# Score rows of an attention kernel: one addition with a minimum per row, over two blocks, in place of two or three pieces and a final minimum

## The chip, the cores and the metric

The kernel runs on one core of one Trainium2 chip, in one launch. The metric is device microseconds of that core. The engines are named as the profile names them: PE (TensorE), DVE (VectorE), ACT (ScalarE), POOL (GpSimd) and SP (SyncE, which here issues all DMAs). Each engine works through its own list of instructions in order, and waits on counting semaphores that other engines raise.

## The reference, cut to what matters

```python
xn = layernorm(x)                                    # x: (4, 512, 128), 16 heads of 8
logits = einsum('bhqd,bhkd->bhqk', q, k) + einsum('bhqd,qkd->bhqk', q, embK[idx])
w = softmax(logits, axis=-1)                         # idx = clip(k - q, -64, 64) + 64
out = einsum('bhqk,bhkd->bhqd', w, v) + einsum('bhqk,qkd->bhqd', w, embV[idx])
s = out.transpose(0, 2, 1, 3).reshape(4, 512, 128) @ Wo.T + bo
g = silu(fp4_ffn(xn))                                # blockwise FP4 rounding ahead of each product
return x + s * g
```

The relative term of a logit depends on the clipped distance of key and query. Outside the band of 64 keys on either side it is the product with one of the two end rows of `embK`.

## The kernel before, in words

The work is cut into 16 **units** (4 batches of 4 query tiles of 128 queries; `qt` is the tile, 0 to 3) and each unit into 16 heads. One unit and head is a **score row** `n`, 0 to 255: a tile of 128 queries by 512 keys. All engines run the same loop over slots `n`, with fixed lags, and the order of every engine's instructions is written out by hand.

A score row passes through these steps. PE forms the scores in one of two PSUM banks `p_s` (`scores`, L1156). The end-row terms are already in them: the key stack `k_st` holds the keys with one end row added (columns 0 to 511) and with the other (columns 512 on), so tiles left of the query's tile are read from the second part. DVE subtracts from zero and adds the rest of the relative term (`partial_rows`, L899): only 256 columns around the diagonal have one, a **window** in `win`. Elsewhere zeros are added. Each piece also yields its minimum, and `row_minimum` (L919) takes the minimum over the pieces at the end of the slot, behind the other DVE work of that slot. ACT takes the exponential with that minimum as bias (`probs`, L701), two slots later; PE turns the row (`turn_probs`, L1169), four slots later; ACT copies it out (`copy_probs`, L706), five slots later; then come the products with the values and the relative values. PE's scores of row `n` wait until DVE has read row `n - 2` out of the same bank (L1162).

The window of four rows (a **group**, `g`) is made ahead: PE forms relative products (`p_r`, L1153), ACT copies them, POOL adds a step (`d_rows_of`, L565, two instructions, L571 and L574), SP writes them skewed into DRAM (`write_d`) and reads them back as `win` (`load_window`, L426), 256 columns for each of the four rows. The group of a unit's first rows comes out of POOL's slot 9 of the unit before.

Beside this run, at fixed slots of each unit, the FP4 network of that unit (quantisation steps shared by DVE and POOL: L949, L954, L959 on DVE, L550, L559, L561 on POOL; reciprocals L1027 on DVE) and the end of earlier units (L617 to L627 on POOL; `y_end`, L1017, on DVE in slot 0; the down product `p_m`, L1269, on PE in slot 1, which waits until `y_end` has read the shared bank `p_m`). In the second unit of each batch DVE also writes the next batch's values (`vv`, L893), ahead of which PE can't project the keys into `p_m` (L1130).

Of the kernel before, what the change touches and what calls it, by code (L numbers as in the profile page):

```python
# [32 lines left out]
ALU = mybir.AluOpType  # L33
# [30 lines left out]
XT = 3 * P - 1  # L64
FCH = [(0, P), (P, P), (2 * P, F - 2 * P)]
# [45 lines left out]
def build(nc, x, Wq, bq, Wk, bk, Wv, bv, Wo, bo, embK, embV, w_gate, w_up, w_down, out):  # L111
# [4 lines left out]
    with ExitStack() as ctx:  # L116
# [43 lines left out]
        win = sb("win", [P, BRING, GRP, WIN])  # L160
        lrow = sb("lrow", [P, LRING, S])
        mins = sb("mins", [P, 8, 4])
# [109 lines left out]
        v_acc = sem("partial_minima_done")  # L272
# [34 lines left out]
        def window_pieces(qt):  # L307

            if qt == 0:
                return [(P, None, 320), (0, P, P), (448, MRP, MRP)]  # L310
            if qt == QT - 1:
                return [(0, None, 256), (448, None, 64), (256, 0, 192)]
            if qt == 1:
                return [(256, None, 256), (0, 0, 256)]
            return [(0, None, 2), (128, 0, 256)]


        pieces = [len(window_pieces(qt)) for qt in range(QT)]

        def acc_before(n):  # L320
            u, h = divmod(n, NH)
            return sum(pieces[v % QT] for v in range(u)) * NH + h * pieces[u % QT]
# [10 lines left out]
        def _(sp):  # L333
# [163 lines left out]
        def _(pool):  # L497
# [77 lines left out]

            pool.wait_ge(g_band, 3)
            for g in range(DRING):
                d_rows_of(g)
# [75 lines left out]
        def _(act):  # L654
# [46 lines left out]
            def probs(n):  # L701
                act.wait_ge(v_l, n + 1)
                act.activation(lrow[:, n % LRING, :], lrow[:, n % LRING, :], ACT.Exp, bias=mins[:, n % 8, 3:4],  # L703
# [95 lines left out]
        def _(dve):  # L799
            dve.memset(p_pv[:, :], 0.0).then_inc(v_const, 1)  # L800
            dve.memset(eps[:, :], LN_EPS).then_inc(v_const, 1)

# [96 lines left out]
            def partial_rows(n):  # L899
# [3 lines left out]
                if j == 0:  # L903
                    dve.wait_ge(s_br[g % BRING], 16 * (g // BRING + 1))
                if n >= LRING:
                    dve.wait_ge(t_t, n - LRING + 1)
                tiles = p_s[n % 2][:, :].rearrange("p (t c) -> p t c", c=P)
                row_tiles = lrow[:, n % LRING, :].rearrange("p (t c) -> p t c", c=P)
                for i, (c, w, size) in enumerate(window_pieces(n // NH % QT)):
                    if size == 2:  # L910
                        src, dst = tiles[:, 0:QT:QT - 1, :], row_tiles[:, 0:QT:QT - 1, :]
                        rel = zeros[:, 0:P].unsqueeze(1).to_broadcast([P, 2, P])
                    else:
                        src, dst = p_s[n % 2][:, c:c + size], lrow[:, n % LRING, c:c + size]
                        rel = zeros[:, 0:1].to_broadcast([P, size]) if w is None else win[:, g % BRING, j, w:w + size]
# [71 lines left out]
            for n in range(SLOTS):  # L987
# [71 lines left out]
                if n < HEADS:  # L1059
                    row_minimum(n)  # L1060
# [36 lines left out]
        def _(pe):  # L1097
# [58 lines left out]
            def scores(n):  # L1156
# [165 lines left out]
```

## Time and profile before

| what | value |
|---|---|
| median of 3 runs | 527.72 us (526.45 to 532.18) |
| span of the profiled execution | 529.9 us, 2.2 above the median |
| TensorE clock, mean granted | 0.986 |
| busy PE / DVE / ACT / POOL | 428.9 / 423.5 / 381.3 / 327.3 us |
| instructions PE / DVE / ACT / POOL | 6237 / 2020 / 761 / 398 |
| DMA | 70.93 MB, mean 134 GB/s |

Of the profiled execution the span is all that is given; no time around it is shown, so sums are made against 529.9 us. The score rows start near 72 us and their exponentials end near 510 us. A group's mean in the profile is the duration of one instruction; neighbours on an engine overlap at their ends, so the distance from start to start is shorter than the duration.

### The profile page before, as it was taken

Reading aid. Unit: us, or ns where it says so; the run is one execution under the profiler, and the core shown is the slowest. Engines: PE = TensorE matmul, PEld = TensorE weight load, DVE = VectorE, ACT = ScalarE, POOL = GpSimd, SP = SyncE. Lnnn points to the kernel's source line nnn. Section 1 sums busy time; section 2 is a strip of 40 time slices with the busy share of each in tenths; the row PEclk is TensorE's granted clock in tenths of the full one; section 3 lists DMA queues with packets and bytes.
Section 4 is the critical chain, followed back from the end, with each engine's and each line's share of the span. In section 5 each row is a group of like instructions: output and inputs, shape, how many; then the busy total and the mean of one; then the engine's idle time right before and its main releaser. Section 6 shows DMA issues by size and latency. Waiting matters only on the chain.

```text
span 529.9 us, 17408 instructions
## 1 busy us (share of the span) xinstructions
PE 428.9 (81%) x6237; PEld 304.5 (57%) x6237; DVE 423.5 (80%) x2020; ACT 381.3 (72%) x761; POOL 327.3 (62%) x398
## 2 busy tenths in 40 slices
PE   1400158779989989899979899899989999999994
PEld 0200035557666756677757657576757676767672
DVE  7602966888978988989869878899879999899962
ACT  2200148778888989688969888889778989898870
POOL 8000743475766676786748585878576768585654
PEclk9999999899998999999989999999999999999998
DMA  5104865534575455427574445356754643534300
GB/s 147 16 5 133 177 168 142 180 121 140 163 179 158 127 155 156 127 88 219 151 172 131 141 135 157 100 153 184 179 140 130 181 145 114 150 111 141 107 14 17
DMA packets 98552, 70.93 MB, mean 134 GB/s; under 512 B 10338, under 2 KB 98210, under 8 KB 98466
## 3 DMA queue, kind: packets, MB, share of 16 engines
q1 hardware_dynamic: 98466, 69.82, 47.6%
q8 instruction: 50, 0.82, 0.7%
q14 instruction: 36, 0.29, 0.2%
HBM read 46.59 MB, written 23.23 MB: 132 GB/s over the span
## 4 chain that ended last, share of the span: by engine, by line
PE 45%; DMA 16%; POOL 12%; DVE 9%; issue 6%; ACT 6%; SPq 4%; POOLq 0%; ACTq 0%; DVEq 0%
PE p_t L1100 13%; PE p_pv L1192 7%; PE p_rv L1218 6%; DMA d_table<-pT 5%; DVE lrow L916 4%; DMA d_skew<-d_rows 4%; DMA win<-d_skew 4%; PE p_s L1166 4%; PE p_m L1100 3%; PE p_m L1256 3%; POOL d_rows L574 3%; PE p_s L1165 3%; ACT lrow L703 2%; POOL steps L571 2%; PE p_r L1153 2%
## 5 line engine op out<-in xcount | busy, mean ns | idle before, releaser
L703 ACT ACTIVATE lrow<-lrow,mins 128x512 f32<-128x512 f32 x256 | 186.8, 730 | 11.3 <-DVE mins L921 10.7
L1100 PE MATMUL p_t<-ident,lrow 128*128 128x128 f32 x1024 | 159.2, 278 | 13.4 <-ACT pT L711 11.1
L711 ACT ACTIVATE pT<-p_t 128x512 f32<-128x512 f32 x256 | 153.5, 600 | 2.3 <-PE p_t L1100 2.1
L1100 PEld LDWEIGHTS p_t<-ident,lrow 128*128 128x128 f32 x1024 | 118.6, 143 | 41.5 <-issue 19.2
L916 DVE CUSTOM_DVE_ANT_0 lrow<-p_s,zeros 128x256 f32<-128x256 f32 (+2 forms) x256 | 93.7, 384 | 49.4 <-PE p_s L1166 30.6
L916 DVE CUSTOM_DVE_ANT_0 lrow<-p_s,win 128x128 f32<-128x128 f32 (+2 forms) x320 | 103.4, 338 | 0.0
L571 POOL TENSOR_TENSOR steps<-band,d_rows 128x512 f32<-128x512 f32 x64 | 67.6, 1056 | 46.0 <-ACT d_rows L719 45.9
L574 POOL TENSOR_TENSOR d_rows<-d_rows,steps 128x512 f32<-128x512 f32 x64 | 82.4, 1288 | 5.0
L1166 PE MATMUL p_s<-k_st,q_st 96*128 96x512 bf16 (+3 forms) x256 | 78.6, 307 | 6.3 <-DMA k_st<-d_parts 4.8
L1192 PE MATMUL p_pv<-pT,vv 128*9 128x128 f32 x2048 | 81.5, 278 | 0.0
L1153 PE MATMUL p_r<-rel_k,q_st 96*128 96x128 bf16 x256 | 36.6, 228 | 42.5 <-DMA q_st<-d_parts 32.8
L719 ACT ACTIVATE d_rows<-p_r 128x512 f32<-128x512 f32 x64 | 38.7, 604 | 41.6 <-PE p_r L1153 33.3
L1165 PE MATMUL p_s<-k_st,q_st 96*128 96x128 bf16 (+2 forms) x192 | 53.6, 279 | 3.7 <-DVE mins L916 3.7
L1192 PEld LDWEIGHTS p_pv<-pT,vv 128*9 128x9 f32 x2048 | 43.6, 90 | 22.5 <-issue 19.8
L1153 PEld LDWEIGHTS p_r<-rel_k,q_st 96*128 96x128 bf16 x256 | 24.5, 107 | 55.6 <-issue 41.1
L916 DVE DVE_READ_ACCUMULATOR2_ANT mins<- 128x1 f32 x640 | 52.0, 81 | 0.0
L1027 DVE RECIPROCAL f_e<-f_e 128x117 f32<-128x117 f32 (+1 forms) x48 | 42.3, 881 | 0.0
L1218 PE MATMUL p_rv<-pT,rel_vl 128*32 128x64 f32 (+1 forms) x1024 | 39.7, 226 | 0.1
L550 POOL TENSOR_TENSOR f_g<-f_g,qrecip 128x352 f32<-128x352 f32 x16 | 12.6, 786 | 43.4 <-DVE qrecip L942 43.4
L1218 PE MATMUL p_rv<-pT,rel_vr 128*32 128x64 f32 (+1 forms) x1024 | 38.7, 225 | 0.0
L921 DVE TENSOR_REDUCE mins<-mins 128x1 f32<-128x3 f32 (+1 forms) x256 | 34.9, 136 | 1.9
L1166 PEld LDWEIGHTS p_s<-k_st,q_st 96*128 96x128 bf16 x256 | 25.4, 99 | 13.0 <-DMA k_st<-d_parts 5.0
(139 smaller groups left out, 691.8 us busy)
## 6 DMA issues: line engine op xcount, KB each, us to landing
win<-d_skew SPq DMA_DIRECT2D x64, 512.0 KB, 4.2
d_skew<-d_rows SPq DMA_DIRECT2D x64, 256.0 KB, 3.8
d_parts<-qk_parts SPq DMA_DIRECT2D x12, 224.0 KB, 3.0
k_st<-d_parts SPq DMA_DIRECT2D x8, 336.0 KB
k_st<-d_parts SPq DMA_DIRECT2D x8, 224.0 KB
d_parts<-qk_parts SPq DMA_DIRECT2D x12, 128.0 KB, 3.9
q_st<-d_parts SPq DMA_DIRECT2D x16, 96.0 KB
d_skew<-zeros SPq DMA_DIRECT2D x2, 512.0 KB, 9.1
```

Of the source, the lines that this page charges most:

```text
L571: pool.tensor_tensor(steps[:, :, :], band[:, :].unsqueeze(1).to_broadcast([P, GRP, P]), rows[:, :, 0:1].to_broadcast([P, GRP, P]), ALU.mul ...
L574: pool.tensor_tensor(rows, rows, steps[:, :, :], ALU.add).then_inc(g_d, 1)
L703: act.activation(lrow[:, n % LRING, :], lrow[:, n % LRING, :], ACT.Exp, bias=mins[:, n % 8, 3:4], scale=-1.0).then_inc(a_p, 1)
L711: act.activation(pT[:, n % PRING, :, :].rearrange("p a b -> p (a b)"), p_t[n % 2][:, :], ACT.Copy)\
L916: dve.tensor_tensor_reduce(dst, src, rel, -1.0, BIG, ALU.add, ALU.min, mins[:, n % 8, i:i + 1])\
L1027: dve.reciprocal(third, third).then_inc(v_f, 1)
L1100: return pe.transpose(dst, src, ident[0:rows, 0:rows])
L1153: last = pe.matmul(p_r[:, j * P:(j + 1) * P], stack(g * GRP + j), rel_k[:, :], start=True, stop=True)
L1165: pe.matmul(p_s[n % 2][:, 0:left], stack(n), k_st[:, b % 2, h // 2, S:S + left], start=True, stop=True)
L1166: pe.matmul(p_s[n % 2][:, left:S], stack(n), k_st[:, b % 2, h // 2, left:S], start=True, stop=True)\
L1192: last = pe.matmul(p_pv[32 * j:32 * j + DK + 1, gh * P:(gh + 1) * P], vv[:, b % 2, kind, h, :], pT[:, (g * GRP + j) % PRING, t, :], start= ...
L1218: last = pe.matmul(dst, tab[lo:hi, t0:t0 + 4 * DK], pT[lo:hi, s0:s0 + NH, tile, q0:q0 + 4], start=(side == 0), stop=(side == 1))
```

## The change

There is one DVE instruction for a score row. Its first operand is the whole row of 512 scores, its second operand two blocks of 256: the window, and 256 zeros that lie behind all windows in the same tensor (`win_zero`, filled once by DVE). For that the tiles of a score row are put in an order in which the two tiles with a window come first (`TILE_AT`). For the first and the last query tile the window's tiles include one that lies outside the sequence's side of the band, so a quarter of the window (64 of 256 columns) has to be zero: POOL zeroes it (`zero_edge`), and the load leaves that quarter out. The minimum is the instruction's own; `row_minimum` and its semaphore are gone, and PE waits for row `n - 2` on the semaphore of the finished row. PE forms the scores in as many products as the new order has runs of neighbouring key columns; turning the row picks each tile from its new place. The scratch for DMA is set to 4096 bytes in `kernel`.

```diff
+TILE_AT = [(3, 0, 1, 2), (0, 1, 2, 3), (1, 2, 0, 3), (2, 3, 0, 1)]
...
+        win_zero = sb("win", [P, BRING * GRP * WIN + WIN])
+        win = win_zero[:, 0:BRING * GRP * WIN].rearrange("p (b g c) -> p b g c", b=BRING, g=GRP)
...
+        def window_edge(g):
+            qt = g * GRP // NH % QT
+            return {0: (0, 64), QT - 1: (192, WIN)}.get(qt)
...
-                sp.dma_start(win[:, g % BRING, :, :], d_skew[g % SRING].rearrange("g p c -> p g c"))\
+                lo, hi = {None: (0, WIN), (0, 64): (64, WIN), (192, WIN): (0, 192)}[window_edge(g)]
+                sp.dma_start(win[:, g % BRING, :, lo:hi], d_skew[g % SRING].rearrange("g p c -> p g c")[:, :, lo:hi])\
...
+            def zero_edge(g):
+                if window_edge(g) is None:
+                    return
+                lo, hi = window_edge(g)
+                if g >= BRING:
+                    pool.wait_ge(v_l, GRP * (g - BRING + 1))
+                pool.memset(win[:, g % BRING, :, lo:hi], 0.0).then_inc(g_edge, 1)
...
             for n in range(SLOTS):
                 if n % GRP == 1 and AHEAD <= n // GRP + AHEAD - 1 < GROUPS:
                     d_rows_of(n // GRP + AHEAD - 1)
+                if n % GRP == 0 and n // GRP + 1 < GROUPS:
+                    zero_edge(n // GRP + 1)
...
-                for i, (c, w, size) in enumerate(window_pieces(n // NH % QT)):
...
-                    dve.tensor_tensor_reduce(dst, src, rel, -1.0, BIG, ALU.add, ALU.min, mins[:, n % 8, i:i + 1])\
-                       .then_inc(v_acc, 1)
-
-            def row_minimum(n):
-                dve.wait_ge(v_acc, acc_before(n + 1))
-                dve.tensor_reduce(mins[:, n % 8, 3:4], mins[:, n % 8, 0:pieces[n // NH % QT]], AX.X, ALU.min)\
-                   .then_inc(v_l, 1)
+                rel = bass.AP(flat.tensor, flat.offset + slot,
+                              [list(flat.ap[0]), [BRING * GRP * WIN - slot, 2], [1, WIN]])
+                halves = [t.rearrange("p (a c) -> p a c", c=WIN) for t in (lrow[:, n % LRING, :], p_s[n % 2][:, :])]
+                dve.tensor_tensor_reduce(halves[0], halves[1], rel, -1.0, BIG, ALU.add, ALU.min,
+                                         mins[:, n % 8:n % 8 + 1]).then_inc(v_l, 1)
...
-                    pe.wait_ge(v_acc, acc_before(n - 1))
-                left = P * qt
-                if left:
-                    pe.matmul(p_s[n % 2][:, 0:left], stack(n), k_st[:, b % 2, h // 2, S:S + left], start=True, stop=True)
-                pe.matmul(p_s[n % 2][:, left:S], stack(n), k_st[:, b % 2, h // 2, left:S], start=True, stop=True)\
-                  .then_inc(t_s, 1)
+                    pe.wait_ge(v_l, n - 1)
+                source = [t * P + (S if t < qt else 0) for t in TILE_AT[qt]]
+                starts = [i for i in range(QT) if i == 0 or source[i] != source[i - 1] + P]
+                for i, end in zip(starts, starts[1:] + [QT]):
+                    last = pe.matmul(p_s[n % 2][:, i * P:end * P], stack(n),
+                                     k_st[:, b % 2, h // 2, source[i]:source[i] + (end - i) * P], start=True, stop=True)
+                last.then_inc(t_s, 1)
```

Three places show what this does to the engines' lists. The first is DVE in slot 1 of a unit (the one at `qt` 2), where a row's pieces (`ISA lrow,mins`, each with a reading of its minimum, `ISA mins`) are followed by the slot's network steps, before:

```order
L916 ISA lrow,mins<-p_s,zeros 128x2x128
L916 ISA mins 128x1
L916 ISA lrow,mins<-p_s,win 128x256
L916 ISA mins 128x1
L949 TENSOR_SCALAR t_b<-f_g 128x352
L928 TENSOR_REDUCE amax<-xn 128x8
L1050 STREAM_TRANSPOSE relT<-p_rv 128x512
L921 TENSOR_REDUCE mins<-mins 128x1
L954 TENSOR_SCALAR t_b<-t_b 128x352
```

and in the changed kernel:

```order
L925 ISA lrow,mins<-p_s,win 128x512
L925 ISA mins 128x1
L951 TENSOR_SCALAR t_b<-f_g 128x352
L930 TENSOR_REDUCE amax<-xn 128x8
L1052 STREAM_TRANSPOSE relT<-p_rv 128x512
L956 TENSOR_SCALAR t_b<-t_b 128x352
```

The row's minimum, which ACT waits for, stood behind three network steps and now stands ahead of them; two pieces became one instruction.

The second is PE at `qt` 2, where the scores of a row stand between the relative products and the turning of an earlier row, before:

```order
L1153 MATMUL p_r<-rel_k,q_st 128x128 x2
L1165 MATMUL p_s<-k_st,q_st 128x256
L1166 MATMUL p_s<-k_st,q_st 128x256
L1100 MATMUL p_t<-ident,lrow 128x128 x4
L1218 MATMUL p_rv<-pT,rel_vl 32x16x4 x4
```

and in the changed kernel:

```order
L1153 MATMUL p_r<-rel_k,q_st 128x128 x2
L1166 MATMUL p_s<-k_st,q_st 128x128 x4
L1100 MATMUL p_t<-ident,lrow 128x128 x4
L1220 MATMUL p_rv<-pT,rel_vl 32x16x4 x4
L1220 MATMUL p_rv<-pT,rel_vr 32x16x4 x4
```

Two products of 256 columns became four of 128. At `qt` 0 one of 512 became 128 and 384; at `qt` 1 and 3 there are two, of 128 and 384, where before there were 128 and 384 or 384 and 128. Over the run that is 640 products where there were 448.

The third is POOL in slots 6 to 10 of the unit at `qt` 3 of the first batch, with the last steps of an earlier unit's attention (L623, L627), the two steps that make the next unit's first window, and a step of the network, before:

```order
L623 TENSOR_TENSOR pv_q<-pv_q,relT 128x128
L627 TENSOR_TENSOR att<-pv_q,rinv 128x128
L571 TENSOR_TENSOR steps<-band,d_rows 128x512
L574 TENSOR_TENSOR d_rows<-d_rows,steps 128x512
L608 TENSOR_TENSOR ffn_gate<-ffn_f,ffn_e 128x128
```

and in the changed kernel:

```order
L631 TENSOR_TENSOR pv_q<-pv_q,relT 128x128
L635 TENSOR_TENSOR att<-pv_q,rinv 128x128
L579 MEMSET win 128x4x64
L567 TENSOR_TENSOR steps<-band,d_rows 128x512
L570 TENSOR_TENSOR d_rows<-d_rows,steps 128x512
L616 TENSOR_TENSOR ffn_gate<-ffn_f,ffn_e 128x128
```

A zero fill now stands ahead of those two steps. There is one for each of the four groups of a unit at `qt` 0 or 3, 32 in all: in slots 0, 4 and 8 of such a unit, and in slot 12 of the unit before.

## Rows read from the trace of the kernel before

**Rows 1.** Page, part 4: shares of the chain that ended last, by engine.

```profile
...
PE 45%; DMA 16%; POOL 12%; DVE 9%; issue 6%; ACT 6%; SPq 4%; POOLq 0%; ACTq 0%; DVEq 0%
...
```

**Rows 2.** Busy time by engine in stretches; here units 6 and 13, and all 16.

```profile
...
244.10:272.40 28.30, 24.62 (x391) 18.23 (x390) 23.01 (x109) 22.46 (x46) 19.30 (x26) 1.00 0.66 174
...
435.80:461.40 25.60, 25.23 (x391) 18.25 (x390) 22.68 (x104) 22.41 (x46) 18.18 (x24) 1.00 0.44 131
...
sum 435.30, PE 402.92 PEld 289.97 DVE 376.39 ACT 366.91 POOL 293.04; mean PE 25.18 PEld 18.12 DVE 23.52 ACT 22.93 POOL 18.32
```

**Rows 3.** Waits, whole run: waiter, whom for; total us, times, longest us.

```profile
...
POOL f_g L559 <- DVE f_g L959: 16.2, 16, 1.7
...
DVE lrow L916 <- DMA win<-d_skew: 12.8, 6, 3.9
...
PE p_t L1100 <- ACT pT L711: 11.1, 22, 1.8
ACT lrow L703 <- DVE mins L921: 10.7, 15, 2.9
...
PE p_m L1269 <- DVE y_end L1017: 5.5, 4, 2.7
DVE lrow L916 <- issue: 5.1, 5, 2.8
...
PE p_m L1130 <- DVE vv L895: 3.9, 3, 1.8
PE p_s L1165 <- DVE mins L916: 3.7, 4, 2.2
...
PE p_m L1100 <- POOL xq L561: 2.8, 7, 0.7
...
```

**Rows 4.** Groups by form, VectorE row pieces: busy us, mean ns of one, idle before.

```profile
...
L916 DVE CUSTOM_DVE_ANT_0 lrow<-p_s,win 128x256 f32<-128x256 f32 x128 | 53.4, 418 | 0.0
...
L916 DVE CUSTOM_DVE_ANT_0 lrow<-p_s,zeros 128x320 f32<-128x320 f32 x64 | 31.1, 485 | 21.5 <-PE p_s L1166 15.0 <-DMA win<-d_skew 4.0 <-issue 1.7
...
L916 DVE CUSTOM_DVE_ANT_1 lrow<-p_s,zeros 128x256 f32<-128x256 f32 x64 | 26.7, 418 | 7.1 <-PE p_s L1166 6.9
...
```

**Rows 5.** Time line, VectorE: a three-piece row's start, and its next instruction; start, us.

```profile
...
200.46 0.49 DVE L916 CUSTOM_DVE_ANT_0 lrow<-p_s,zeros 128x320 f32<-128x320 f32 x1 [0.94 <-PE p_s L1166]
...
201.42 0.87 DVE L1065 TENSOR_SCALAR f_e<-f_e 128x352 f32<-128x352 f32 x1
...
```

**Rows 6.** Time line, VectorE: rows 0 and 1 of unit 6 (two pieces each).

```profile
...
241.26 0.42 DVE L916 CUSTOM_DVE_ANT_1 lrow<-p_s,zeros 128x256 f32<-128x256 f32 x1 [0.23 <-PE p_s L1166]
...
241.95 0.29 DVE L1017 TENSOR_TENSOR y_end<-p_m,bo_row 128x128 f32<-128x128 f32 x1
...
243.32 1.13 DVE L949 TENSOR_SCALAR t_b<-f_g 128x352 uint32<-128x352 uint32 x1
...
245.20 0.11 DVE L921 TENSOR_REDUCE mins<-mins 128x1 f32<-128x2 f32 x1
...
```

**Rows 7.** Time line, TensorE: relative products, then scores of a unit-5 row.

```profile
...
228.98 0.28 PE L1153 MATMUL p_r<-rel_k,q_st 96*128 96x128 bf16 x2
229.10 0.22 PE L1165 MATMUL p_s<-k_st,q_st 96*128 96x128 bf16 x1
...
229.31 0.61 PE L1100 MATMUL p_t<-ident,lrow 128*128 128x128 f32 x4
...
```

**Rows 8.** Chain of waits, 240 to 272 us: start, us, what.

```profile
...
247.92 0.94 POOL f_g L559
...
257.43 1.30 POOL d_rows L574
258.74 4.23 DMA d_skew<-d_rows
263.00 6.87 DMA win<-d_skew
...
```

**Rows 9.** Time line, GpSimd: the nearest zero fill at the start.

```profile
...
1.08 0.74 POOL L500 MEMSET pT<- 128x768 f32 x1
...
```

More of the change, by code:

```diff
@@ L271, in build @@
         t_s = sem("scores_done")
-        v_acc = sem("partial_minima_done")
+        v_zero = sem("window_zeros_ready")
+        g_edge = sem("window_edges_zeroed")
         v_l = sem("score_rows_done")
@@ L305, in job_free, with edges_before @@
                 eng.wait_ge(m_free, JOB[(name, i)])
[L307 to L322, printed above, removed]
+        def window_edge(g):
+            qt = g * GRP // NH % QT
+            return {0: (0, 64), QT - 1: (192, WIN)}.get(qt)
+        def edges_before(g):
+            return sum(window_edge(i) is not None for i in range(g))
         def rel_needs(eng, n_group):
@@ L574, in d_rows_of @@
                 pool.tensor_tensor(rows, rows, steps[:, :, :], ALU.add).then_inc(g_d, 1)
+            def zero_edge(g):
[5 more added lines that the diff above has]
+                pool.memset(win[:, g % BRING, :, lo:hi], 0.0).then_inc(g_edge, 1)
             pool.wait_ge(g_band, 3)
+            zero_edge(0)
             for g in range(DRING):
@@ L702, in probs @@
                 act.wait_ge(v_l, n + 1)
-                act.activation(lrow[:, n % LRING, :], lrow[:, n % LRING, :], ACT.Exp, bias=mins[:, n % 8, 3:4],
+                act.activation(lrow[:, n % LRING, :], lrow[:, n % LRING, :], ACT.Exp, bias=mins[:, n % 8:n % 8 + 1],
                                scale=-1.0).then_inc(a_p, 1)
@@ L801, in _ @@
             dve.memset(eps[:, :], LN_EPS).then_inc(v_const, 1)
+            dve.memset(win_zero[:, BRING * GRP * WIN:], 0.0).then_inc(v_zero, 1)
             def ln_statistics(u0, u1, done):
@@ L904, in partial_rows @@
                     dve.wait_ge(s_br[g % BRING], 16 * (g // BRING + 1))
+                    if window_edge(g) is not None:
+                        dve.wait_ge(g_edge, edges_before(g + 1))
+                if n == 0:
+                    dve.wait_ge(v_zero, 1)
                 if n >= LRING:
                     dve.wait_ge(t_t, n - LRING + 1)
-                tiles = p_s[n % 2][:, :].rearrange("p (t c) -> p t c", c=P)
-                row_tiles = lrow[:, n % LRING, :].rearrange("p (t c) -> p t c", c=P)
-                for i, (c, w, size) in enumerate(window_pieces(n // NH % QT)):
[L910 to L915, printed above, removed]
-                    dve.tensor_tensor_reduce(dst, src, rel, -1.0, BIG, ALU.add, ALU.min, mins[:, n % 8, i:i + 1])\
-                       .then_inc(v_acc, 1)
-            def row_minimum(n):
-                dve.wait_ge(v_acc, acc_before(n + 1))
-                dve.tensor_reduce(mins[:, n % 8, 3:4], mins[:, n % 8, 0:pieces[n // NH % QT]], AX.X, ALU.min)\
-                   .then_inc(v_l, 1)
+                slot = (g % BRING * GRP + j) * WIN
+                flat = win_zero[:, :]
+                rel = bass.AP(flat.tensor, flat.offset + slot,
[3 more added lines that the diff above has]
+                                         mins[:, n % 8:n % 8 + 1]).then_inc(v_l, 1)
             def quant_max(kind, u, src):
@@ L1058, in _ @@
                     dve.tensor_copy(pv_q[:, :, :], pvt[:, :, 0:DK]).then_inc(m_free, 1)
-                if n < HEADS:
-                    row_minimum(n)
                 u = due(n, 9)
@@ L1173, in turn_probs @@
                 for t in range(QT):
-                    last = turn(p_t[n % 2][:, t * P:(t + 1) * P], lrow[:, n % LRING, t * P:(t + 1) * P])
+                    i = TILE_AT[n // NH % QT].index(t)
+                    last = turn(p_t[n % 2][:, t * P:(t + 1) * P], lrow[:, n % LRING, i * P:(i + 1) * P])
                 last.then_inc(t_t, 1)
@@ L1310 @@
     from concourse.bass_utils import run_bass_kernel_spmd as _run
-    nc = _bacc.Bacc("TRN2", target_bir_lowering=False, num_devices=1)
+    nc = _bacc.Bacc("TRN2", target_bir_lowering=False, num_devices=1, dynamic_dma_scratch_size=4096)
     arrays, args = {}, []
```

3 lines of the change are left out of this document (1 added, 2 removed).

## The prediction

> **What bounds the kernel now.** I read four views, in this order. The chain of waits [rows 1] mixes all engines: PE has 45% of it, DMA 16%, POOL 12%, DVE 9%. No engine alone sets the end, so the share of busy time on DVE (80% of the span) says little about what less work on it is worth. Next come the stretches by unit [rows 2]. In unit 13, which has no projections to make for a next batch, PE is busy 25.23 of 25.60 us; nothing that DVE gives up can buy much there. In unit 6 PE is busy 24.62 of 28.30 us, so 3.7 us are lost to a wait. Over the 16 stretches PE stands idle 435.30 - 402.92 = 32.4 us. That is the whole stock from which a gain can come, save for stalls short enough to lie under the modelled tails of matmuls.
>
> The list of waits [rows 3] says whose they are. PE waits 11.1 us for ACT's copies of turned rows (22 times), and for DVE 5.5 us (`y_end`, 4 times), 3.9 us (`vv`, 3 times) and 3.7 us (a score bank, 4 times); 2.8 us go to POOL's `xq`, which follows a DVE step. DVE itself waits 12.8 us, in 6 places, for a window.
>
> Last, what lies behind the late windows is a loop through three engines, seen in unit 6. DVE starts row 0 at 241.26 us [rows 6] and the rounding step frees POOL at 247.92 us [rows 8]: 6.7 us, in which DVE hardly rests, for four score rows and the network steps between. POOL then works without a pause up to 257.43 + 1.30 = 258.73 us: 10.8 us. The skewed write takes 4.23 us and the window's load 6.87 us [rows 8], to 269.87 us, and only then can DVE start row 0 of unit 7. The loop is 28.6 us, just the length of the unit. In the other units it ends a little ahead of need. So the kernel sits near a tie: PE's own work on one side, this loop on the other.
>
> **A score row on DVE.** Pieces of 256 columns take 418 ns and of 320 columns 485 ns [rows 4], so 64 columns cost 67 ns, and 512 columns come to 418 + 4 x 67 = 686 ns. That two blocks in one operand cost no more is shown by the piece of two blocks of 128, also 418 ns [rows 4]. Neighbours overlap: two pieces of 418 ns take from 241.26 to 241.95 us, 0.69 us [rows 6], so each gives up 0.07 us, and the new row occupies 0.62 us. A row of two pieces now costs 0.69 us and a final minimum of 0.11 us [rows 6]: 0.80 us, saving 0.18 us. A row of three pieces stands from 200.46 to 201.42 us [rows 5]: 0.96 us, saving 0.34 us, or some 0.26 us where other work fills the wait ahead of the final minimum. I take 0.30 us. Over 128 rows of each kind that is 61 us of DVE's time. Hardly any of it is on the path by itself: it counts at the places below. The minimum is moved too. In slot 1 DVE is past the row's pieces at 243.32 us, but the final minimum starts at 245.20 us, behind three network steps [rows 6]; now it is ready with the row, so ACT's wait of 10.7 us for minima [rows 3] should nearly go.
>
> **Where PE's idle time shrinks.**
> 1. Unit boundaries (`y_end`, 5.5 us in 4 waits [rows 3], and the late windows). The DVE stretch of the loop holds four rows: 0.7 us less at `qt` 1 and 2, 1.2 us less at `qt` 0 and 3. A window with an edge loads a quarter less; of 6.87 us [rows 8] that is worth between 0 and 1.7 us, and I take 0.4, as most of a load of this size may be its fixed part. Against this stands the zero fill. The nearest row is 0.74 us for 768 columns [rows 9]; 256 columns lie between a third of that and all of it, and I take 0.3 us. Of a unit's fills at `qt` 0 and 3 the one in slot 4 lies in POOL's wait for the rounding step, some 1 us each time (16.2 us in 16 [rows 3]), and only the one in slot 8 is in the loop. The loop gets some 1.1 us shorter either way, so 4 waits give back about 4 us, at most 5.5 us, and the load on the queues is smaller too.
> 2. `vv` (3.9 us in 3). It stands behind four rows of its unit; 0.7 us each, more in the first, which ends a longer backlog: 2.3 us, between 0 and 3.9.
> 3. The score bank (3.7 us in 4, the longest 2.2). Part follows idle time of DVE for which the trace names no cause (5.1 us, longest 2.8 [rows 3]); half: 1.9 us, between 0 and 3.7.
> 4. `xq` (2.8 us in 7, none over 0.7). DVE's step comes 0.7 to 1.2 us earlier: 2.5 us, between 0 and 2.8.
> 5. ACT gets minima earlier. PE waits for ACT where ACT has copies for the next batch, which stay: 2 of 11.1 us, between 0 and 10.7.
>
> The sum is 12.7 us.
>
> **What is added on PE.** 192 products more, 64 at `qt` 0 and 128 at `qt` 2, each with its own load of the same weights. The columns stay 512 per row. The trace has short products in a row: two of 128 columns start 229.10 - 228.98 = 0.12 us ahead of the next, 0.06 us each, and a score row of 128 and 384 columns takes 229.31 - 229.10 = 0.21 us [rows 7]. Four of 128 then take 0.24 us at most. From below the price is zero: the row of 128 and 384 already fits its columns. From above it is a whole product of 0.06 us, or 11.5 us in all. I take 0.006 us each, 1.1 us, as a load of weights is hidden in these rows. The Trainium skill, "TensorE: Matmul & The Clock Gate", section "Back-to-back issue gap", speaks against this: it gives some 81 ns per product of 128 columns in a sustained stream, since weight load and product share the pace. By it four would take 0.32 us, an estimate, and the gain would fall to about 4 us; the 0.06 us of these rows stand against it, and the sum goes by them.
>
> The rest costs nothing on a path. The 32 fills are 10 us of POOL, which is busy 62%. DVE's new wait for a fill is met four slots ahead; POOL's wait ahead of a fill is for rows over eight slots back. SP's list keeps its length. DVE's one fill of zeros lies in the start, ahead of its first wait.
>
> **Sum.** 529.9 - 12.7 + 1.1 = 518.3 us against the profiled execution, whose span is 2.2 us above the median of 527.72 us; so **516 us**, -2.2%.
>
> **Rivals.**
> - *PE and ACT fill the gap* (chance 0.21). What DVE stops waiting for comes to wait for PE: unit 13 has 0.4 us of idle PE. Then only the four `y_end` waits shrink, and 529.9 - 4 + 1.1 - 2.2 gives 525 us. For it speaks the near tie; against it, that the waits of rows 3 name DVE.
> - *More comes free* (0.15). All of 5.5, 3.9, 3.7 and 2.8 us go, and 10.7 us of ACT's waits reach PE: 26.6 us less, 502 us. For it: the waits come late in the same units and add up. Against: the loop caps units 2, 6 and 10.
> - *Weight loads come into the open* (0.10, slower). Place: the row's products at `qt` 2 and 0 on PE. If each added product costs 0.10 us, 192 make 19.2 us, and 529.9 - 12.7 + 19.2 - 2.2 gives 534 us. It decides from 12.7 / 192 = 0.066 us on, just above the 0.06 us of a whole product in rows 7.
> - *Short products keep a slower pace* (0.05). Every 128-column product takes 0.08 us: 64 rows lose 0.11 us and 64 lose 0.02 us, 8.3 us, which gives 523 us. This is the pace that the skill's section states.
> - That the row doesn't become one instruction is excluded by its list; that it costs more than by its columns, by the piece in two blocks.
>
> **How the numbers follow.** The forecast (0.49) covers 510 to 522 us: each of the five terms at about half or one and a half. The range reaches to the rival with more (502) and to that with less (525): 502 to 526 us; it leaves out the slower case and the ends. A measurement of this kernel tells about 1% (5.3 us) from no change. Faster by more than that are the forecast and the greater gain: 0.64; within 1% the two rivals at 523 to 525 us: 0.26; slower: 0.10.
>
> **What would show it.** 256 DVE row instructions of about 0.69 us; DVE some 50 us less busy; PE's waits for `y_end`, `vv` and `xq` down to a third; ACT's wait for minima under 2 us; boundaries of unit 3 and 7 about 1 us earlier in their units; from first score product to first turning product 0.21 to 0.24 us at `qt` 2; PE's idle time in the units down from 32 to some 20 us. Wrong would be: windows landing as late as now within the unit (the loop isn't shortened by DVE), or 0.3 us and more for the four products, or waits for ACT that grow by what those for DVE lose.

## The result and the profile after

The changed kernel takes 521.07 us in the median of 4 runs (518.81 to 523.05), the kernel before in the runs beside it 527.09 us. The ratio is 0.9863 with a 95% interval of 0.9818 to 0.9908: 6 us or 1.4% faster. Forecast were 516 us, a range of 502 to 526, and faster by over 1% with a chance of 0.64. The profiled execution has a span of 520.3 us.

The page's busy times and its chain show that the work moved as described: DVE is 48.6 us less busy than the 423.5 us before, PE has 192 products more and 60% of the chain in place of 45% [rows 1].

```profile
PE 433.5 (83%) x6429; PEld 316.6 (61%) x6429; DVE 374.9 (72%) x997; ACT 379.9 (73%) x761; POOL 338.3 (65%) x430
...
PE 60%; SPq 8%; POOL 8%; ACT 8%; issue 6%; DMA 6%; DVE 4%; POOLq 0%; ACTq 0%; DVEq 0%
...
L925 DVE CUSTOM_DVE_ANT_1 lrow<-p_s,win 128x512 f32<-128x512 f32 x240 | 164.1, 684 | 97.4 <-PE p_s L1166 80.8
```

The waits of the whole run, as [rows 3]: who waits, for whom, total, times, longest. First the one of these that grew most, in the kernel before, then the changed kernel:

```profile
DVE lrow L916 <- PE p_s L1166: 37.5, 65, 2.3
```

```profile
DVE lrow L925 <- PE p_s L1166: 84.4, 120, 2.7
...
PE p_t L1100 <- ACT pT L719: 11.2, 24, 1.5
...
DVE lrow L925 <- issue: 8.7, 3, 3.3
...
ACT lrow L711 <- DVE mins L925: 5.7, 5, 2.0
DVE lrow L925 <- DMA win<-d_skew: 5.6, 3, 2.8
...
PE p_s L1166 <- DVE mins L925: 5.3, 4, 2.0
...
PE p_m L1130 <- DVE vv L904: 3.4, 3, 1.7
...
PE p_m L1271 <- DVE y_end L1019: 1.6, 2, 1.4
```

PE's wait for `y_end` fell by 3.9 us and the one for `xq` from 2.8 to 0.4 us; the one for `vv` (3.9 before) fell by 0.5, the one for ACT's copies (11.1) did not fall, and the one for a score bank (3.7) grew by 1.6. The wait that grew most is DVE's for PE's scores, from 37.5 us in 65 places to 84.4 in 120: most of what DVE gave up, it now waits for PE.

The stretches by unit, as [rows 2], show where time was gained and given back; first the kernel before, units 5, 6, 7, 10 and 11. Columns: start and end, length, busy PE (instructions), PEld, DVE, ACT, POOL, granted TensorE clock, DMA share, GB/s.

```profile
215.00:244.07 29.07, 26.99 (x401) 19.64 (x400) 25.98 (x112) 23.83 (x50) 21.87 (x25) 1.00 0.42 124
244.07:272.40 28.33, 24.66 (x391) 18.26 (x390) 23.04 (x109) 22.49 (x46) 19.33 (x26) 1.00 0.66 173
272.40:298.35 25.95, 25.61 (x388) 18.49 (x387) 23.59 (x136) 22.81 (x47) 17.81 (x23) 0.93 0.49 136
...
356.04:382.72 26.68, 24.83 (x391) 18.21 (x390) 23.93 (x109) 22.62 (x47) 19.32 (x26) 1.00 0.72 185
382.72:409.89 27.17, 24.48 (x388) 17.86 (x387) 22.66 (x135) 22.31 (x46) 17.35 (x22) 1.00 0.50 133
```

The same units of the changed kernel, and the sum over all 16:

```profile
206.31:235.26 28.95, 27.01 (x407) 19.69 (x406) 23.16 (x64) 23.71 (x49) 22.27 (x26) 1.00 0.45 132
235.26:260.50 25.24, 24.68 (x417) 19.18 (x416) 19.93 (x57) 22.40 (x46) 19.18 (x27) 1.00 0.68 175
260.50:288.31 27.81, 25.83 (x391) 19.29 (x390) 19.23 (x55) 22.51 (x46) 18.96 (x27) 0.94 0.50 128
...
345.91:370.66 24.75, 24.42 (x417) 19.16 (x416) 20.21 (x56) 22.41 (x47) 18.80 (x26) 1.00 0.71 181
370.66:400.14 29.48, 27.12 (x391) 20.06 (x390) 19.51 (x57) 22.51 (x46) 19.28 (x28) 0.88 0.47 120
...
sum 428.42, PE 402.64 PEld 298.04 DVE 325.96 ACT 363.94 POOL 301.56; mean PE 25.17 PEld 18.63 DVE 20.37 ACT 22.75 POOL 18.85
```

Unit 5 is as long as before, and so is unit 4 (28.63 and 28.65 us), with DVE some 3 us less busy in each. Units 6 and 10 gain 3.1 and 1.9 us, and units 7 and 11 give back 1.9 and 2.3 us. PE's idle time in the 16 stretches is 428.42 - 402.64 = 25.8 us, from 32.4.

The lengths of the stretches compare less simply. The last one of the kernel before goes to 510.90 us, 2.3 us past the start of its last exponential (508.53 us), with PE busy throughout; the last one of the changed kernel ends at that start (497.16 us). From the first exponential's start to the last's it is 432.9 us before and 428.4 us after, 4.5 us less: PE's idle time in between fell by 6.6 us, and its busy time grew by 2.0 us. Units 0, 2 and 15 give some 1 us each of these 4.5, units 6 and 7 together 1.2, and units 10 and 11 together take 0.4. A second profile of the kernel before (`a2_before`) has 435.9 us there, so that single profiles leave some 3 us open.

What is given back in units 7 and 11 has a place: the window of the *second* group of units 3, 7 and 11. In unit 11 its load is issued at 371.2 us and takes 5.6 us, to 376.8. DVE's row starts at 376.96 after 3.13 us that the profile puts down to "issue", and PE waits behind it. These rows are of the view of the tile `win`, the time line of DVE, the time line of PE and the stretches of 2 us around it:

```profile
L426 SPq DMA_DIRECT2D win<-d_skew x1: 370/370/370, 371.2 to 371.2; - x1
...
DMA to landing us min/median/max: 5.6/5.6/5.6
```

```profile
376.96 0.69 DVE L925 CUSTOM_DVE_ANT_1 lrow<-p_s,win 128x512 f32<-128x512 f32 x1 [3.13 <-issue]
```

```profile
377.71 0.61 PE L1166 MATMUL p_s<-k_st,q_st 96*128 96x128 bf16 x2 [2.03 <-DVE mins L925]
```

```profile
376.00:378.00 2.00, 0.28 (x2) 0.29 (x3) 1.04 (x3) 0.31 (x1) 1.92 (x2) 0.79 0.23 51
378.00:380.00 2.00, 2.00 (x26) 1.41 (x28) 1.77 (x7) 1.39 (x3) 0.69 (x3) 0.50 0.64 139
380.00:382.00 2.00, 2.00 (x20) 1.67 (x13) 0.34 (x1) 0.77 (x3) 1.92 (x3) 0.50 0.61 188
382.00:384.00 2.00, 2.00 (x30) 1.25 (x29) 1.22 (x3) 0.87 (x2) 1.76 (x6) 0.51 0.37 69
384.00:386.00 2.00, 2.00 (x23) 1.36 (x21) 0.70 (x2) 1.90 (x5) 1.92 (x2) 1.00 0.39 132
```

So a wait of PE of 2.03 us is followed by 6 us at a granted clock of 0.50, the 1.2 GHz level. The stall costs more than it lasts here: unit 11 has PE busy for 27.12 us, and for 24.33 us at a clock of 1.00 in the run with cut key loads below (`c2_kcut`). The Trainium skill, "TensorE: Matmul & The Clock Gate", section "HAM oscillation — how this bites in real kernels", tells the same of a kernel that waits for a transfer again and again: each wait is paid twice, as idle time and as a slower start after it. The trace agrees for this wait, but not for every one.

The kernel before has the same stall at the same place of unit 11. The second window's load is issued at 383.4 us and takes 5.6 us, DVE's row starts at 389.04 us, and PE waits 2.21 us (time lines of DVE and of PE, before):

```profile
389.04 0.42 DVE L916 CUSTOM_DVE_ANT_0 lrow<-p_s,zeros 128x256 f32<-128x256 f32 x1 [2.78 <-issue]
```

```profile
389.95 0.34 PE L1165 MATMUL p_s<-k_st,q_st 96*128 96x384 bf16 x1 [2.21 <-DVE mins L916]
```

There the granted clock is 1.00 in the 6 us that follow, with PE busy for 5.90 of them. No run shows why the clock fell after one of these two waits and not after the other.

What delays the window shows in SP's list (time line of SP, the same place in unit 7):

```profile
249.34 0.38 SPq L419 DMA_DIRECT2D d_skew<-d_rows  x1
...
250.31 0.34 SPq L394 DMA_DIRECT2D k_st<-d_parts  x1
254.58 0.36 SPq L426 DMA_DIRECT2D win<-d_skew  x1
254.98 1.51 SPq L394 DMA_DIRECT2D k_st<-d_parts  x1
256.59 0.38 SPq L419 DMA_DIRECT2D d_skew<-d_rows  x1
```

The first write goes out at 249.34 us and SP then stands before the window's load, which waits for that write, until 254.58. POOL had the next rows at 252.33 us (its step at 251.06 takes 1.27), but their write stands behind that load and a key load of the next batch, until 256.59.

### The profile page after: what moved, and what is told of

Same layout as the page of the kernel before. It is cut to its first block, busy times and chain, and to the rows that moved or that the text cites. A ratio compares the mean times of both kernels' runs of the same rounds, so it can differ in the third digit from the quotient of the medians.

```text
span 520.3 us, 16831 instructions
## 1 busy us (share of the span) xinstructions
PE 433.5 (83%) x6429; PEld 316.6 (61%) x6429; DVE 374.9 (72%) x997; ACT 379.9 (73%) x761; POOL 338.3 (65%) x430
## 4 chain that ended last, share of the span: by engine, by line
PE 60%; SPq 8%; POOL 8%; ACT 8%; issue 6%; DMA 6%; DVE 4%; POOLq 0%; ACTq 0%; DVEq 0%
PE p_t L1100 17%; PE p_pv L1194 10%; PE p_s L1166 9%; PE p_rv L1220 8%; PE p_m L1100 5%; PE p_m L1258 4%; ACT lrow L711 3%; SPq L366 3%; PE p_r L1153 3%; ACT pT L719 2%; POOL d_rows L570 2%; DMA win<-d_skew 2%; DMA d_skew<-d_rows 2%; PE p_m L1271 2%; DMA k_st<-d_parts 2%
## 5 line engine op out<-in xcount | busy, mean ns | idle before, releaser
L925 DVE CUSTOM_DVE_ANT_1 lrow<-p_s,win 128x512 f32<-128x512 f32 x240 | 164.1, 684 | 97.4 <-PE p_s L1166 80.8
L1100 PE MATMUL p_t<-ident,lrow 128*128 128x128 f32 x1024 | 159.5, 279 | 13.4 <-ACT pT L719 11.2
L1100 PEld LDWEIGHTS p_t<-ident,lrow 128*128 128x128 f32 x1024 | 120.4, 143 | 32.4 <-issue 16.9
L1166 PE MATMUL p_s<-k_st,q_st 96*128 96x128 bf16 (+1 forms) x640 | 101.5, 257 | 9.9 <-DVE mins L925 5.3
L1166 PEld LDWEIGHTS p_s<-k_st,q_st 96*128 96x128 bf16 x640 | 46.8, 99 | 27.6 <-issue 9.0
L1220 PEld LDWEIGHTS p_rv<-pT,rel_vl 128*32 128x32 f32 (+1 forms) x1024 | 23.5, 109 | 14.7 <-issue 13.2
L1220 PEld LDWEIGHTS p_rv<-pT,rel_vr 128*32 128x32 f32 (+1 forms) x1024 | 24.0, 109 | 10.3 <-issue 8.1
L1258 PE MATMUL p_m<-gate_up_w,xqT 128*128 128x352 f32 x64 | 27.9, 518 | 0.0
L775 ACT ACTIVATE ffn_e<-p_m 128x128 f32<-128x128 f32 x16 | 4.4, 277 | 28.4 <-PE p_m L1271 28.4
```

The source lines that it names most:

```text
L925: dve.tensor_tensor_reduce(halves[0], halves[1], rel, -1.0, BIG, ALU.add, ALU.min, mins[:, n % 8:n % 8 + 1]).then_inc(v_l, 1)
L1100: return pe.transpose(dst, src, ident[0:rows, 0:rows])
L1166: last = pe.matmul(p_s[n % 2][:, i * P:end * P], stack(n), k_st[:, b % 2, h // 2, source[i]:source[i] + (end - i) * P], start=True, stop=True)
L1220: last = pe.matmul(dst, tab[lo:hi, t0:t0 + 4 * DK], pT[lo:hi, s0:s0 + NH, tile, q0:q0 + 4], start=(side == 0), stop=(side == 1))
L1258: pe.matmul(p_m[:, 0:F], xqT[:, :], gate_up_w[:, k, :], start=True, stop=True).then_inc(m_full, 1)
```

## The experiments

Theories: **A**, the key loads of the next batch (slots 39 to 49, beside the passage from the third to the fourth unit) and SP's ordered list make the second window late, and this ate the gain; **B**, PE's own pace in the other units leaves nothing to gain there. Two parts of the change were also done alone.

**Is the start part of the gain?** The first exponential starts at 75.60 us before and at 68.78 us after. `a1_scratch` is the kernel before with only the changed kernel's scratch; `a2_before` is the kernel before again.

```diff
-    nc = _bacc.Bacc("TRN2", target_bir_lowering=False, num_devices=1)
+    nc = _bacc.Bacc("TRN2", target_bir_lowering=False, num_devices=1, dynamic_dma_scratch_size=4096)
```

> The kernel before, with the one line of the change that sets the DMA scratch to 4096 bytes, and nothing else. In the changed kernel the first score row starts at 65.30 us, in the kernel before at 72.47 us. Theory A: the scratch setting shortens the start; then the first row comes near 65 us here too, and the kernel is 4 to 7 us faster than before. Rival B: the 7.2 us are the slow start of the one profiled execution of before (its time was the highest of its runs, 532.18 against 526.3 to 527.7 us); then this kernel takes 526 to 528 us, and where its first row starts differs from run to run whatever the setting.

> The kernel before, unchanged, for a second profiled execution of it. Theory A (the setting of the DMA scratch shortens the start): the first score row starts near 72 us again. Rival B (the start differs from run to run): it starts between 65 and 72 us, and the span is shorter than 529.9 us by about as much; the score rows' part, 72.47 us to the last exponential near 510 us, stays at 437 us within 1 us.

Measured: 526.88 us for `a1_scratch`, ratio 1.0019 (0.9984 to 1.0054). Its first exponential starts at 70.88 us, that of `a2_before` at 69.79, in a span of 527.1. The scratch has no effect that shows, and the start differs by some 6 us between executions of one kernel. The expectation that the rest would then be the same within 1 us failed: from the first exponential to the end `a2_before` takes 457.3 us and the first profile 454.3. The changed kernel takes 451.5 there.

**Moving the key loads, and SP's order.** `a3_kdefer` moves them to slots 50 to 60; `a4_swap` issues the write of the next group ahead of the window's load in slot 44; `c1_kspread` puts one load beside each group (slots 40 to 60, `40 + i * 4`).

```diff
-                    if due_batch(n, 39 + i * 2):
-                        load_k(due_batch(n, 39 + i * 2), i)
+                    if due_batch(n, 50 + i * 2):
+                        load_k(due_batch(n, 50 + i * 2), i)
```

```diff
+                early = QT * NH - 20
-                if n % GRP == 2 and AHEAD < g <= GROUPS:
+                if n % (QT * NH) == early and g + 1 <= GROUPS:
+                    write_d(g - 1)
+                if n % GRP == 2 and AHEAD < g <= GROUPS and n % (QT * NH) != early + 2:
                     write_d(g - 1)
```

> The changed kernel, with the six loads of the next batch's keys on SP moved from slots 39 to 49 of a batch to slots 50 to 60, away from the passage to the third unit's successor. Theory A: the changed kernel's gain in units 6 and 10 (3.1 and 2.0 us) is given back in units 7 and 11 (1.9 and 2.3 us) because the window of the second group of these units lands late, behind SP's ordered list and the key loads; then DVE's idle times of 2.3, 3.3 and 3.1 us at those groups shrink by half or more, units 3, 7 and 11 get 1 to 2.5 us shorter each, and the whole 3 to 7 us shorter than the changed kernel. Rival B: PE and ACT set the pace there anyway; then the window lands earlier but the time stays within 1 us of the changed kernel.

> The changed kernel, with SP's order altered once per batch: in slot 44 of a batch the next group's skewed write is issued ahead of the window load of the group before, not two slots behind it, so that this write no longer stands behind the landing of the earlier write. Theory A (the late second window comes from SP's ordered list): the write goes out some 4 us earlier (in the profile of the changed kernel the rows were ready at 252.34 us and the write was issued at 256.59 us), the window of the second group of units 3, 7, 11 lands 2 to 4 us earlier, but the first group's window may land later by as much as SP then waits for the rows; net 1 to 5 us shorter than the changed kernel. Rival B (the wait only changes place, from the second group to the first, or PE sets the pace): the same time within 1 us, with DVE's idle time now at the first group of those units.

> The changed kernel, with the six loads of the next batch's keys spread from every second slot (39 to 49 of a batch) to every fourth (40 to 60), so that about one stands beside each group's window. Theory A (the key loads and the window path share the DMA engines, and six loads close together make two or three windows late by 2 to 3 us each, which also brings the granted clock of the unit down, 0.88 in unit 11): each window gets later by less than the 1 to 3 us that it lands ahead of need; units 6 and 7 together go from 53.0 to 50 to 51 us, units 10 and 11 from 54.2 to 50 to 51, the whole to 511 to 516 us. Rival B (the loads cost their time wherever they stand, as the two moves before this one showed: units 6 and 7 together took 52.7 to 54.0 us in all three orders): 519 to 522 us.

Measured: 521.06, 520.00 and 529.22 us; ratios 0.9910 (0.9876 to 0.9944), 0.9892 (0.9860 to 0.9924) and 1.0038 (1.0004 to 1.0072). Units 6 and 7 take 24.75 and 29.22 us in the first run, 27.42 and 25.31 in the second, 26.19 and 29.31 in the third; together 53.97, 52.73 and 55.50 us, and 53.05 in the changed kernel.

In `a4_swap` the stall stands at the first window again: DVE waits 10.9 us for windows in three places, and PE 6.6 us for `y_end`. The rival was right there, the wait changes its place.

In `a3_kdefer` and `c1_kspread` something else happens, which neither theory names: the last key load is issued at slot 60, and PE then waits for the keys themselves ahead of the next batch's first row. The waits of the first, then of the third run:

```profile
PE p_s L1166 <- DMA k_st<-d_parts: 12.2, 4, 4.4
```

```profile
DVE lrow L925 <- issue: 1.3, 1, 1.3
```

```profile
PE p_s L1166 <- DMA k_st<-d_parts: 11.5, 4, 4.8
```

One of the four, some 5 us long, stands at the start of every kernel here; the other three, 7.7 us in `a3_kdefer` and 6.7 us in `c1_kspread`, are new. So deferring the loads did nearly clear the late windows: DVE's waits for them fell from 14.3 us (5.6 and 8.7, above) to 1.3, and PE's wait for `y_end` is gone. What that gave went to the late keys, and the rival's time came for another reason than the rival's. `c1_kspread` pays the late keys too and keeps most of its late windows (DVE waits 12.7 us for them). My expectation that spread loads would hide failed clearly. How its 8 us against the changed kernel divide between the two is not shown, and with the last load at slot 60 it does not test the spreading by itself.

**Taking the loads' bytes away**, with every instruction and wait kept (third and fourth batch), in the changed kernel (`c2_kcut`) and in the one before (`c3_before_kcut`):

```diff
-                src = d_parts[b % 2, e::2, a:a + gn, :, S:QKCOLS].rearrange("m a d c -> (a d) m c")
+                cols = QKCOLS - S if b < 2 else 64
+                src = d_parts[b % 2, e::2, a:a + gn, :, S:S + cols].rearrange("m a d c -> (a d) m c")
-                sp.dma_start(k_st[r0:r0 + gn * DK, b % 2, :, :], src).then_inc(s_kl[b % 2], 16)
+                sp.dma_start(k_st[r0:r0 + gn * DK, b % 2, :, 0:cols], src).then_inc(s_kl[b % 2], 16)
```

> The changed kernel; the key loads of the third and fourth batch carry 64 of 896 columns (so these batches compute with other keys), with all instructions, waits and their order on SP kept. The loads of the second batch, beside units 2 and 3, are whole and serve as a control. Theory A (share of the DMA engines): units 6 and 7 together go from 53.0 to about 50 us, units 10 and 11 from 54.2 to about 50, units 2 and 3 stay at 52 to 53; the whole 5 to 8 us shorter, 513 to 516 us. Rival B (SP's ordered list, in which a window load stands ahead of the next write, whatever the loads carry): units 6, 7, 10 and 11 stay within 1 us, the whole within 2 us of 521.

> The kernel before, with the same cut of the key loads of the third and fourth batch to 64 of 896 columns (other keys). Theory A (these loads took the gain of the change): without them the kernel before gains less than the changed one, so that the two differ by 8 us or more where they differ by 5 to 6 now; this kernel takes 522 to 525 us. Rival B (the changed kernel's units at the first two query tiles stand at PE's own pace, 28.7 and 28.9 us against 28.6 and 29.1 before, and give nothing with or without the loads): both kernels gain the same 5 to 8 us, this one takes 518 to 521 us, and the difference stays at 4 to 6 us.

Measured: 514.12 us, ratio to before 0.9733 (0.9684 to 0.9781), and 520.50 us, 0.9854 (0.9808 to 0.9900). Units 6 and 7 of the changed kernel so cut, then of the kernel before so cut:

```profile
235.08:259.81 24.73, 24.41 (x417) 19.16 (x416) 20.25 (x56) 22.40 (x46) 18.78 (x26) 1.00 0.53 143
...
259.81:284.55 24.74, 24.31 (x391) 18.34 (x390) 20.59 (x57) 22.40 (x47) 19.32 (x28) 1.00 0.40 112
```

```profile
240.25:265.62 25.37, 24.39 (x391) 18.23 (x390) 23.18 (x109) 22.48 (x46) 18.57 (x25) 1.00 0.54 155
265.62:290.83 25.21, 24.35 (x388) 17.84 (x387) 23.57 (x136) 22.46 (x47) 18.06 (x24) 1.00 0.43 129
```

Two things follow. The traffic of these loads on the DMA engines costs 7 us, and not their entries in SP's list: the list was kept, and the stalls and the low clock of units 7 and 11 are gone. Units 2 and 3 of `c2_kcut`, beside which the loads stayed whole, take 52.1 us, and 52.3 in the changed kernel; DVE's wait of 3.3 us in unit 3 is still there. But the loads cost 7 us in both kernels. Without them the two differ by 6.4 us, with them by 6.0, each with some 2 to 4 us of uncertainty. So theory A names a true cost, but nothing shows that it ate the gain, and the runs are as B has it: without the loads a pair of such units gains 1.1 us from the change, and units 4 and 5 nothing (the changed kernel's windows land 1 to 6 us ahead of need there).

**PE's price alone**: `b3_split` is the kernel before with the score products cut as the change cuts them.

```diff
-                pe.matmul(p_s[n % 2][:, left:S], stack(n), k_st[:, b % 2, h // 2, left:S], start=True, stop=True)\
+                for lo, hi in [[(0, P), (P, S)], [(0, P), (P, S)], [(0, P), (P, 2 * P), (2 * P, 3 * P), (3 * P, S)],
+                               [(0, 3 * P), (3 * P, S)]][qt]:
+                    at = S + lo if lo < left else lo
...
```

> The kernel before, with PE's score products cut as the change cuts them (four of 128 columns in place of two at the third query tile, 128 and 384 in place of one of 512 at the first), 192 products more, everything else as before. By the sum of the prediction these cost 192 x 0.006 = 1.1 us, so the time stays within 2 us of the kernel before, and PE's four products take about 0.21 to 0.24 us. Rival (a product of 128 columns holds PE for some 0.08 us): 8 us slower, and the units at the third query tile 1 to 2 us longer each.

Measured: 527.87 us, ratio 1.0003 (0.9961 to 1.0044). Four products at the third query tile, each with its own load of weights, take 0.22 us in the changed kernel (a row of its chain of waits: start, us, what):

```profile
361.56 0.22 PE p_s L1166 x4
```

That is 0.055 us each. The 0.32 us, an estimate, that the Trainium skill's pace would make ("TensorE: Matmul & The Clock Gate", "Back-to-back issue gap", some 81 ns per product of 128 columns) does not show here; the measurement decides.

**The earlier minimum alone**: `b2_earlymin` is the kernel before with `row_minimum` right behind its pieces.

```diff
+                    row_minimum(n)
...
-                if n < HEADS:
-                    row_minimum(n)
```

> The kernel before, with each row's final minimum issued right behind its pieces instead of at the end of the slot; pieces, products and windows as before. The prediction gave the earlier minimum 2 us (PE's waits for ACT). Theory A (PE's 11 us of waits for ACT's copies are chains from PE to ACT and back, in which the minimum has no part): ACT's waits for minima shrink from 10.7 us, PE's waits for ACT stay at 10 to 12 us, and the time stays within 2 us of the kernel before; DVE may lose the cover for the wait ahead of the final minimum, some 0.08 us for each row. Rival B: 2 to 5 us faster, and most of the change's gain is the place of the minimum.

Measured: 538.10 us, ratio 1.0167 (1.0107 to 1.0227), 9 us slower; neither theory had that. The group of the minimum and PE's waits:

```profile
L921 DVE TENSOR_REDUCE mins<-mins 128x1 f32<-128x3 f32 (+1 forms) x256 | 39.8, 156 | 8.9
```

```profile
PE p_t L1099 <- ACT pT L711: 10.7, 21, 1.8
...
PE p_m L1268 <- DVE y_end L1018: 8.4, 6, 3.2
PE p_m L1099 <- POOL xq L561: 7.1, 9, 1.0
```

Before, the minimum took 34.9 us with 1.9 us of idle time ahead of it; now 39.8 and 8.9. With these 12 us more on DVE, PE waits 2.9 us longer for `y_end`, 4.3 for `xq`, 1.3 for `vv` and 1.9 for the score bank. So the kernel stands near a tie, and the two sides differ: with 12 us more on DVE it is 9 us slower, with 49 us less 6 us faster. ACT's wait for minima fell from 10.7 to 7.0 us, and PE's waits for ACT stay at 10.7 us; the place of the minimum has no part in them.

**Fills and smaller loads**: `b4_nofill` is the changed kernel without fills and with whole window loads (the outer 64 columns keep what was loaded).

```diff
-            return {0: (0, 64), QT - 1: (192, WIN)}.get(qt)
+            return None
```

> The changed kernel without the 32 zero fills on POOL and with whole window loads (the outer 64 columns of the first and last query tile keep what was loaded, so those scores are not the reference's). The prediction gave a fill 0.3 us and the smaller load 0.4 us in the loop from one unit's windows to the next. Theory A (in steady state PE sets the pace, and both only move a window's landing by some tenths of a us): within 2 us of the changed kernel, 519 to 523 us. Rival B (the fills hold POOL up ahead of the rows, or the smaller loads relieve the DMA engines): without fills 2 to 4 us faster, or with whole loads 2 to 4 us slower.

Measured: 524.47 us, ratio 0.9919 (0.9884 to 0.9955). The interval overlaps that of the changed kernel, so its size stays open; it leans to the rival's second half, that whole loads cost 2 to 4 us. PE's wait for `y_end` is back:

```profile
PE p_m L1271 <- DVE y_end L1019: 5.6, 5, 2.6
```

DVE's rows are the same, so their shortening alone does not take that wait away. Units 6 and 7 take 28.26 and 25.00 us in this profile, together 53.3 against 53.1 in the changed kernel: here too the wait changes its place more than it goes away.

**A better version**: each key load cut in two by heads, the second part issued after the first window of the next batch, where windows land 2 to 6 us early; after 8 heads (`d1_khalf`, whose lines follow) or after 4 (`d2_kthird`, with 2 and 4 in place of 4 and 8).

```diff
+                lo, hi = (0, NH // 2) if b == 0 else (4, NH // 2) if rest else (0, 4)
...
+                    if due_batch(n, QT * NH - 3 + i):
+                        load_k(due_batch(n, QT * NH - 3 + i), i, True)
...
+                if n % (QT * NH) == 8 and b:
+                    pe.wait_ge(s_kl2[b % 2], 16 * 6 * ((b + 1) // 2))
```

> The changed kernel, with each key load of the next batch cut into two by heads: heads 0 to 7 at the old slots (39 to 49), heads 8 to 15 after the window of the next batch's first group (slots 61 to 66), where windows land 2 to 5 us ahead of need; PE waits for the second half ahead of its ninth row. Cutting these loads to 7% of their bytes gave 7 us (514 us). Theory A (what counts is how much the loads move while windows have no time to spare): half of that gain, 516 to 519 us, with units 6 and 7 together at 51 to 52 us and units 4 and 8 still at 28.7. Rival B (as with the loads spread over every fourth slot, which came out at 529 us, each load makes the windows near it late whatever its size): 521 to 527 us.

> As the run before it, with the cut after heads 0 to 3: a quarter of the bytes at slots 39 to 49, three quarters at slots 61 to 66, and PE waits ahead of its fifth row. Theory A: three quarters of the 7 us come free, less what PE then waits for the larger rest in unit 4, 8 and 12; 515 to 518 us if that wait is nothing, up to 522 us if the rest lands 1 to 2 us late each time. Rival B: no faster than the changed kernel, because the rest now makes windows of the next unit late (its DVE waits at groups 17, 33 and 49).

Measured: 514.00 us (513.94 to 518.35), ratio to before 0.9734 (0.9669 to 0.9800), and 533.34 us, 1.0072 (1.0037 to 1.0107). Units 6 and 7 of the first:

```profile
237.82:262.56 24.74, 24.41 (x417) 19.14 (x416) 20.27 (x56) 22.40 (x47) 18.78 (x26) 1.00 0.60 168
262.56:287.58 25.02, 24.35 (x391) 18.30 (x390) 20.66 (x57) 22.49 (x47) 19.37 (x28) 1.00 0.48 129
```

It gets more than the half of the 7 us that I expected: units 6 and 7 take 49.8 us and unit 8 stays at 28.65. The second kernel has the same short units 6 and 7, but PE waits for the rest of the keys in units 4, 8 and 12 (19.2 us in 4 waits, of which the one at the start stands in every kernel), and unit 8 takes 34.62 us, at a granted clock of 0.90 in the mean:

```profile
PE p_s L1175 <- DMA k_st<-d_parts: 19.2, 4, 5.4
```

So the part that goes late has to land before its need: behind the keys of 8 heads it does, behind those of 4 heads it comes too late.

## Why the prediction was right, and where it was not

The kernel is faster by more than 1%, as forecast, and the range holds the time, near its slow end: of the 12 us forecast only 6 came. Step by step:

- **Bound.** The near tie is confirmed by `b2_earlymin` and by the unchanged units 4 and 5.
- **DVE's row.** 684 ns against 686, DVE 48.6 us less busy against some 50. Right.
- **Unit boundaries** (-4 us). PE's `y_end` waits fell by 3.9 us, the size forecast, but the step took this as time gained by the shortened loop. Hardly any of it was: in the profiled execution units 7 and 11 lost 4.2 of the 5.0 us that units 6 and 10 gained. The prediction followed only the first window of a unit through its loop and not the second, which shares SP's list and the DMA engines with the key loads. Without the key loads of two batches the kernel before waits 1.6 us for `y_end`, once, in unit 2, where its loads are whole (`c3_before_kcut`): the loads stand behind these waits more than DVE's four rows do. `b4_nofill` also leaves open how much of the 3.9 us DVE's rows gave.
- **`vv`** (-2.3 us): missed, -0.5. The step took DVE's rows ahead of `vv` for a backlog. They are a chain that starts at PE. In unit 5 DVE waits 0.48 us for PE's scores, then come row, rounding and `vv`, which ends at 211.17 us, 2.66 us after the row's start, against 2.80 before (time line of DVE, after):

```profile
208.51 0.69 DVE L925 CUSTOM_DVE_ANT_1 lrow<-p_s,win 128x512 f32<-128x512 f32 x1 [0.48 <-PE p_s L1166]
...
209.26 0.52 DVE L961 SCALAR_TENSOR_TENSOR f_g<-f_g,t_b 128x352 f32<-128x352 f32 x1
209.70 1.27 DVE L902 TENSOR_TENSOR vv<-p_m,v_bias 128x128 f32<-128x128 f32 x6
```

- **Score bank** (-1.9 us): missed, +1.6. It rested on idle time of DVE "for which the trace names no cause". The cause of the longest is a late window, and the trace of before held it: a load issued at 383.4 us that takes 5.6 us, DVE's row at 389.04 and PE's wait of 2.21. The change left that standing, as the rows at 371.2 and 376.96 us show.
- **`xq`** (-2.5 us): -2.4. Right.
- **ACT's minima** (-2 us): missed. ACT's wait for them fell to 5.7 us, not under 2, and PE's wait for ACT stayed (11.1 to 11.2 us).
- **PE's products** (+1.1 us): right within its error; `b3_split` bounds them between -2 and +2.3 us. Four take 0.22 us, inside the 0.21 to 0.24 forecast.
- **Fill and load.** 0.31 us against 0.3 for a fill, 3.5 against 4.0 us for a load, against 0.4 less.

The three missed terms are 1.8 + 3.5 + 2.1 = 7.4 us; the idle time of PE came down by 6.6 us and not by 12.7. A price was left out altogether: the lower clock behind a stall, 2.8 us in unit 11 and 1.5 in unit 7 (PE busy 27.12 and 25.83 us against 24.33 and 24.31 in `c2_kcut`). The kernel before pays it too, 1.3 us in unit 7 (25.61 us against 24.35 in `c3_before_kcut`), so that only the difference counts: over all 16 units PE is busy 2.0 us longer after the change, added products included. The rival by which PE and ACT fill the gap (525 us) described units 4 and 5 better than the forecast did; 521 us lies between the two. No run separates how the 6 us divide among the shorter rows and the smaller loads; the earlier minimum by itself brought nothing (`b2_earlymin`).

## What to carry to other kernels

Before a wait is booked as a gain, follow the chain behind it to its start: if it begins at the engine that waits (PE's scores ahead of `vv`), making a step in it faster gives back that step alone, not the queue around it. Follow every transfer of a loop, not only the one that is late now, and look at what else uses the DMA engines in that stretch; a load that has to be there can be cut so that what is needed later moves where transfers have time to spare. When a load is moved, look first at who waits for it: `a3_kdefer` cleared the waits that it was made for, and PE then waited for the load itself.

## What was not expected of the hardware

A PE wait of 2.03 us was followed by 6 us at the 1.2 GHz level, so that a late transfer was paid twice; a wait of 2.21 us at the same place of the kernel before was followed by a clock of 1.00. A small instruction moved right behind those that it reads took 0.027 us of idle time and 0.02 us of duration more each time (7.0 and 4.9 us in 256), in a kernel that came out 9 us slower. And the key loads of two batches cost 7 us by their traffic alone, in both kernels (`c2_kcut`, `c3_before_kcut`), while whole loads, with half of their bytes moved to where windows land 2 to 6 us early, took the time down as far (`d1_khalf`, 514.00 us, against 514.12 in `c2_kcut`).
